# Attention and a feed-forward layer on one core: the V product cut into two column halves, W turned later, the first max rows sent earlier

**Profile.** One profiled execution on the slowest core, in us unless ns is written; L12 is line 12 of the kernel. 1 busy time (PEld: TensorE's weight loads), 2 busy tenths in 40 slices (PEclk: granted clock), 3 DMA queues, 4 the chain that ended last, 5 costly groups with the idle time before them and its releaser, 6 DMA issues.

```text
span 440.4 us, 7395 instructions
## 1 busy us (share of the span) xinstructions
PE 400.5 (91%) x2237; PEld 158.8 (36%) x2237; DVE 350.3 (80%) x414; ACT 297.5 (68%) x580; POOL 42.8 (10%) x88
## 2 busy tenths in 40 slices
PE   4399299999999999999969999999999999999954
PEld 3144133333333333333323333333333333454423
DVE  4399388889888989888857898889898887756666
ACT  3400177878788888888857887888888787556561
POOL 9510000000000000000000000000000000022321
PEclk9999999999999999999979999999999999999996
DMA  4467120002001100110021000100000000000020
GB/s 125 87 207 228 49 70 19 1 15 70 17 0 29 63 11 1 35 62 5 0 60 45 4 0 25 62 15 1 1 2 3 0 4 0 3 0 1 0 72 25
DMA packets 9790, 15.64 MB, mean 36 GB/s; under 512 B 1497, under 2 KB 6489, under 8 KB 9305
## 3 DMA queue, kind: packets, MB, share of 16 engines
q1 hardware_dynamic: 9272, 14.88, 11.3%
q10 hardware_dynamic: 480, 0.26, 0.3%
HBM read 8.59 MB, written 5.24 MB: 31 GB/s over the span
## 4 chain that ended last, share of the span: by engine, by line
PE 84%; DVE 6%; DMA 3%; ACT 2%; issue 2%; ACTq 2%; POOL 0%; POOLq 0%; SPq 0%; DVEq 0%
PE max_ps L404 32%; PE ring_ps L433 29%; PE ring_ps L422 17%; DVE neg_max L774 3%; PE max_ps L452 2%; DMA q_stack<-max_turned 2%; ACTq L646 2%; ACT probs L728 1%; PE ring_ps L413 1%; PE max_ps L493 1%; PE max_ps L484 1%; DMA x_sb<-in_L_attn_inputs_dram 1%; PE max_ps L476 1%; PE ring_ps L476 0%; DVE qk_parts L862 0%
## 5 line engine op out<-in xcount | busy, mean ns | idle before, releaser
L774 DVE TENSOR_REDUCE neg_max<-max_ps 128x1 f32<-128x1024 f32 x256 | 301.6, 1220 | 59.6 <-PE max_ps L404 59.6
L728 ACT ACTIVATE probs<-ring_ps 128x512 f32<-128x512 f32 x512 | 268.6, 603 | 85.3 <-PE ring_ps L422 83.6
L422 PE MATMUL ring_ps<-q_stack,k_stack 64*128 64x512 f32 x512 | 206.5, 471 | 0.5
L404 PE MATMUL max_ps<-k_stack,q_stack 62*128 62x512 f32 x512 | 175.6, 464 | 21.4 <-DMA q_stack<-max_turned 7.8
L433 PE MATMUL ring_ps<-probs,v_aug 128*32 128x512 f32 x1024 | 137.9, 611 | 0.0
L404 PEld LDWEIGHTS max_ps<-k_stack,q_stack 62*128 62x128 f32 x512 | 82.5, 199 | 149.7 <-DVE neg_max L774 121.3
L422 PEld LDWEIGHTS ring_ps<-q_stack,k_stack 64*128 64x128 f32 x512 | 85.9, 187 | 54.3 <-ACT probs L728 47.2
L997 POOL TENSOR_TENSOR max_high<-neg_max,no_max 128x16 bf16<-128x16 f32 x16 | 3.5, 222 | 334.6 <-DVE neg_max L774 334.6
L433 PEld LDWEIGHTS ring_ps<-probs,v_aug 128*32 128x32 f32 x1024 | 20.2, 108 | 32.1 <-ACT probs L728 14.0
L674 ACT ACTIVATE max_turned<-ring_ps 32x128 fp32r<-32x128 f32 x16 | 4.3, 267 | 28.6 <-PE ring_ps L413 28.6
L1036 POOL TENSOR_TENSOR rstd<-var_eps,minus_half 128x4 f32<-128x4 f32 (+1 forms) x10 | 9.0, 899 | 41.5 <-DVE var_eps L831 41.5
(11 more groups left out here) (68 smaller groups left out, 124.3 us busy)
## 6 DMA issues: line engine op xcount, KB each, us to landing
k_stack<-k_parts SPq DMA_DIRECT2D x28, 128.0 KB
q_stack<-q_parts SPq DMA_DIRECT2D x28, 128.0 KB
k_parts<-qk_parts SPq DMA_DIRECT2D x4, 512.0 KB, 4.4
q_parts<-qk_parts SPq DMA_DIRECT2D x8, 256.0 KB, 4.8
x_sb<-in_L_attn_inputs_dram SPq DMA_DIRECT2D x4, 256.0 KB, 4.1
out_dram<-o_sb SPq DMA_DIRECT2D x3, 256.0 KB, 2.3
k_stack<-qk_parts SPq DMA_DIRECT2D x8, 64.0 KB
q_stack<-max_turned SPq DMA_DIRECT2D x32, 8.0 KB
```

What stands on the lines that cost most here:

```text
L404: mm = nc.tensor.matmul(max_ps[:, e % 2, half, :], q_stack[first:first + MAX_ROW, buf, tile // HS2, h % 2, tile % HS2 * P:(tile % HS2 + 1) ...
L422: nc.tensor.matmul(ring_ps[:, slot(fill_rank(0, u, last)), :], k_stack[at:at + ALL_ROWS, j % BUF, h % 2, tile * P:(tile + 1) * P].bitcast( ...
L728: nc.scalar.activation(probs[:, s % 2, SCORE_ORDER[h], :], ring_ps[:, slot(fill_rank(0, u, last)), :], ACT.Exp, scale=SCALE).then_inc(ring ...
L774: nc.vector.tensor_reduce(neg_max[:, tile // (NT // 2), column:column + 1], max_ps[:, e % 2, :, :].rearrange("p k t -> p (k t)"), AX.X, AL ...
```

**Starting point.**

| | before |
|---|---|
| time, median of 3 runs | 443.48 us (443.38 to 444.04) |
| the profiled execution: time, span | 442.26 us, 440.4 us |
| PE busy | 400.5 us (91%) |
| DVE busy, of it max reductions | 350.3 us (80%), 301.6 us in 256 |
| ACT busy, of it exponentials | 297.5 us (68%), 268.6 us in 512 |
| V product (L433), busy | 137.9 us in 1024 matmuls |
| max matmuls (L404), idle before them | 21.4 us |
| mean granted TensorE clock | 0.981 of full speed |

**Computes.**

```python
x4 = x.reshape(B, T, 16, 8).transpose(0, 2, 1, 3)
q, k, v = x4 * rotation[None, :, None, :], x4 * entangle[None, :, None, :], x4
weights = softmax(einsum('bhid,bhjd->bhij', q, k) / sqrt(8), axis=-1)
attn = einsum('bhij,bhjd->bhid', weights, v).transpose(0, 2, 1, 3).reshape(B, T, 128)
x = layernorm(x + attn)
x_prev = x shifted by one token, zero at the start
xr, xk = (mu * x + (1 - mu) * x_prev for mu in (mu_r, mu_k))
ffn = sigmoid(xr @ W_r.T) * (square(relu(xk @ W_k.T)) @ W_v.T)
out = layernorm(x + ffn)
```

**Patch.** The V product of a step is written in two halves of 256 columns: one behind each max unit. Behind unit 0 of step s comes the second half of the product of step s-2, behind unit 1 the first half of the product of step s-1; the product of the first key tile of a half stays whole, behind unit 1. Probabilities have three buffers in place of two, and the copy of the finished sums moves behind the second exponential of its step. The W are turned ahead of max unit 8 and not ahead of the first unit, into a ring bank. The first maxima are turned ahead of unit 18 and not 20, and SyncE sends them ahead of the loads of group 1 and the stores of batch 1. `o_sb` shares memory with `y_sb`.

```diff
+    QCOLS = BANK // 2
+    PROBS = 3
-        probs = sb("probs", [P, 2, GH, HALF], F32)
+        probs = sb("probs", [P, PROBS, GH, HALF], F32)
-        o_sb = sb("o_sb", [P, B * NT, C], F32)
+        o_sb = y_sb
...
+            sp.wait_ge(ring_drained, 1)
+            store_max_rows(0, 0)
+
             sp.wait_ge(parts_stored[0], 6 * 16)
...
-
-            sp.wait_ge(ring_drained, 1)
-            store_max_rows(0, 0)
...
-            def weigh(n, s, j, last=False):
+            def weigh(n, s, j, side_of, last=False):
                 tile = s % HS
+                if tile == 0 and side_of == 1:
+                    return
                 pe.wait_ge(ring_drained, fill_rank(n, GH * s + GH - 1, last) + 1)
+                columns_of = slice(0, BANK) if tile == 0 else slice(side_of * QCOLS, (side_of + 1) * QCOLS)
                 for h in range(GH):
-                    mm = nc.tensor.matmul(ring_ps[VW * h:VW * (h + 1), RING, :],
-                                          v_aug[:, j % BUF, tile, h, :], probs[:, s % 2, h, :],
-                                          start=(tile == 0), stop=(tile == HS - 1), tile_position=(0, VW * h))
-                mm.then_inc(pv_done, 1)
+                    mm = nc.tensor.matmul(ring_ps[VW * h:VW * (h + 1), RING, columns_of],
+                                          v_aug[:, j % BUF, tile, h, :], probs[:, (j + s) % PROBS, h, columns_of],
+                                          start=(tile == 0), stop=(tile == HS - 1 and side_of == 1),
+                                          tile_position=(0, VW * h))
+                if tile == 0 or side_of == 1:
+                    mm.then_inc(pv_done, 1)
...
-                    if s == 1:
-                        pe.wait_ge(v_staged, n + 1)
-                    if s % HS == 1 and not (first and s == 1):
-                        pe.wait_ge(acc_saved, 2 * n + s // HS)
-                    if s > 0:
-                        weigh(n, s - 1, j, last)
-                    elif not first:
-                        weigh(n - 1, STEPS - 1, j - 1)
+                        if part == 1 and s == 1:
+                            pe.wait_ge(v_staged, n + 1)
+                        if part == 1 and s % HS == 1 and not (first and s == 1):
+                            pe.wait_ge(acc_saved, 2 * n + s // HS)
+                        behind = s - 2 + part
+                        if behind >= 0:
+                            weigh(n, behind, j, 1 - part, last)
+                        elif not first:
+                            weigh(n - 1, STEPS + behind, j - 1, 1 - part)
...
-            pe.wait_ge(w_scaled, 2)
...
-                if e == UNITS * (LEAD - 1):
+                if e == 2 * GH:
+                    pe.wait_ge(high_set, FIRST)
+                    pe.wait_ge(low_set, FIRST)
+                    pe.wait_ge(w_landed, 3 * 16)
+                    for i in range(3):
+                        tr = nc.tensor.transpose(ring_ps[:, 1, i * P:(i + 1) * P], w_sb[:, i, :], ident[:, :])
+                    tr.then_inc(w_turned, 1)
+                if e == GUNITS // 2 + 2:
                     pe.wait_ge(max_split, SPLITS)
+                    turn_max(0, 0)
+                if e == UNITS * LEAD - 1:
                     pe.wait_ge(high_set, FIRST + 2)
-                    pe.wait_ge(low_set, FIRST)
                     pe.wait_ge(whole_set, 2)
-                    turn_max(0, 0)
+                    pe.wait_ge(w_scaled, 2)
...
-                    if not (first and s < 2):
-                        act.wait_ge(pv_done, STEPS * n + s - 1)
+                    if not (first and s < PROBS):
+                        act.wait_ge(pv_done, STEPS * n + s + 1 - PROBS)
...
-                        if s == 1 and h == 0 and not first:
+                        if s == 1 and h == 1 and not first:
                             save_sums(n - 1, 1)
-                        if s == HS + 1 and h == 0:
+                        if s == HS + 1 and h == 1:
                             save_sums(n, 0)
```

More of the change, by code:

```diff
@@ L393, in _ @@
                     tr.then_inc(x_turned, 1)
[L395 to L398, removed]
             def max_half(e, buf, half):
@@ L616, in _ @@
             group(NG - 1, (NG - 1) % BUF, 0, last=True)
-            weigh(NG - 1, STEPS - 1, (NG - 1) % BUF, last=True)
+            weigh(NG - 1, STEPS - 2, (NG - 1) % BUF, 1, last=True)
+            for side_of in range(2):
+                weigh(NG - 1, STEPS - 1, (NG - 1) % BUF, side_of, last=True)
             pe.wait_ge(early_scaled, 1)
@@ L661, in _ @@
                     turn_q_rows(h, a)
[L663 to L666, removed]
             act.wait_ge(x_turned, 2 * B)
@@ L671, in _ @@
                                      scale=columns[:, which:which + 1]).then_inc(whole_set, 1)
+            act.wait_ge(w_turned, 1)
+            nc.scalar.activation(w_T[:, 0:2, :].rearrange("p i c -> p (i c)"), ring_ps[:, 1, 0:2 * P], ACT.Identity)\
+                .then_inc(w_scaled, 1)
+            nc.scalar.activation(w_T[:, 2, :], ring_ps[:, 1, 2 * P:3 * P], ACT.Identity, scale=0.5).then_inc(w_scaled, 1)
             def copy_turned(half, rank):
@@ L712, in before_exponential, with group @@
                     take_gate(2)
-            def group(n, first=False, last=False):
+            def group(n, j, first=False, last=False):
                 for s in range(STEPS):
@@ L727, in group @@
                         act.wait_ge(ring_filled, fill_rank(n, u, last) + 1)
-                        nc.scalar.activation(probs[:, s % 2, SCORE_ORDER[h], :], ring_ps[:, slot(fill_rank(0, u, last)), :], ACT.Exp,
+                        nc.scalar.activation(probs[:, (j + s) % PROBS, SCORE_ORDER[h], :], ring_ps[:, slot(fill_rank(0, u, last)), :], ACT.Exp,
                                              scale=SCALE).then_inc(ring_drained, 1)
-                        if s == 1 and h == 0 and not first:
+                        if s == 1 and h == 1 and not first:
                             save_sums(n - 1, 1)
-                        if s == HS + 1 and h == 0:
+                        if s == HS + 1 and h == 1:
                             save_sums(n, 0)
@@ L738, in _ @@
             copy_turned(0, 0)
-            group(0, first=True)
+            group(0, 0, first=True)
             with act.Fori(0, (NG - 2) // BUF) as k:
                 for j in range(1, BUF + 1):
-                    group(k * BUF + j)
-            group(NG - 1, last=True)
+                    group(k * BUF + j, j)
+            group(NG - 1, (NG - 1) % BUF, last=True)
             save_sums(NG - 1, 1)
```

**Predicted.** VectorE's reductions set the 2.61 us step before; after the change TensorE would bound it at about 2.48 us. 443.5 - 14 (steps) - 3 (start) + 1.5 (last steps) = 428; stated as 427 us, range 417 to 437.

**Outcome.** Run time went down by 0.68%.

The changed kernel took 440.23 us (median of 5 runs, 439.56 to 441.52), the kernel before 443.48 us in the same comparison. The ratio is 0.9932, 95% interval 0.9911 to 0.9953: 0.7% faster, a gain of some 3 us. 427 us had been forecast, a gain of some 16.

A forecast was written before the change was run, and what follows sets the result against it.

The forecast's parts named there:

- the danger: SyncE's queue at the start: with the first max rows sent first, the rest moves back and group 0's second max rows wait.
- a landing near 72: Group 0's second max rows, behind the next load's issues to 69.8 us, land near 72 us; second half began near 74 to 75.
- The 3 us expected from the start: Group 0 starts some 10 us earlier, but its second max rows come late, so only some 3 us of gain remain.
- the chance of 0.92 for "faster": Chance given that the changed kernel is faster than the kernel before: 0.92, against 0.05 for slower.
- the "same" that had been given 0.03: Chance given that the changed kernel takes the same time as the kernel before: 0.03.
- 0.66 us of fill and 0.56 us for half a product: TensorE per max unit in the middle steps: 1.23 us together, just above a reduction's 1.18, so a step takes about 2.48 us.
- 14 us for the steps: Gain over about 109 steps that have max units and follow the start, 0.13 us each.
- a fixed part of 0.13 us: Estimated part of a whole V product's 1.00 us on TensorE that does not halve when the product is cut.
- The other side: If a half product takes 0.66 us or more, no gain per step; with late rows and tail, about 446 us.
- the forecast had ScalarE off the path: In the steps, the lag of half a step and three buffers keep ScalarE off the path that bounds them.
- 1.5 us of loss: In the last 11 steps, without max units, the doubled fixed cost of the cut V product loses 1.5 us.

**Why the prediction was wrong.**

**The main cause of the small gain.** The change's new sending order costs more than it gives. With the first max rows sent first, the load of group 1, the stores of batch 1 and the load of group 2 all move back, and group 0's second max rows, which are sent behind that load, land at 81.55 us, 9.81 us after the first of their two transfers was issued; TensorE and VectorE stand for 16 us. That wait takes back the 9 us that the earlier start of group 0 gave, and most of what the cut V product gave. With only the load of each group moved behind those rows, the changed kernel took 422.35 us in place of 440.23. With only the first rows put back behind the stores it took 430.85 us. With the first rows alone sent earlier in the kernel before, whose V product is whole, the time rose from 442.59 to 453.67 us.

**The step that failed.** The forecast had seen the danger and followed the queue to its end: a load of group 1 from about 39.5 us on, the stores landed 22.9 us later, 7.4 us for the issues of the next load, 69.8 us, then "a landing near 72". The first part held: the rows were issued at 71.0 us. The last term did not. It priced the landing of the second rows at about 2 us, as for an empty queue, though these rows were the last of a queue into which 1 MB of loads had just been put (eight transfers of 128 KB). The kernel before had shown that very price in the same situation: its first max rows, issued behind loads and stores, took 8.82 us to land. That row was read as a wait that the change removes, and not as the price of whatever small transfer is last. The 3 us expected from the start became a loss: the second half of group 0 began at 81.60 us, against 75.36 before, which is 6.2 us later. That is 9 of the 13 us by which 427 missed. With it went the chance of 0.92 for "faster": 0.7% is nearer to the "same" that had been given 0.03.

The Trainium skill, DMA: Bandwidth & Descriptors, section "Queues, rings and completion order", states that on each DMA engine the descriptors of a queue are consumed in ring order. The runs here agree: from the start of their issue the rows took 10.6 us behind the load, and less than 3 us with the load behind them. In the changed kernel the DMA engines still moved 37 to 55 GB/s in each 2 us from 72 to 80 us, and nothing from 81 us on, so the rows landed with the last of the load. The engines were busy for only 12 to 14% of that time; what makes a load trail off so slowly was not tried.

**What held: the V product.** The forecast was 0.66 us of fill and 0.56 us for half a product, 1.23 us a unit and 2.48 us a step (twice 1.23 is 2.46, by which its 14 us for the steps would be 16). The trace has 0.66 and 0.57, 1.23 and 2.46. The half product rested on a fixed part of 0.13 us for which no row was given; it came out as 0.14 (2 times 0.57 less 1.00), so that this term held is in part luck. The other side, a half product of 0.66 us or more and a time of about 446 us, did not come about; its 446 cannot be worked out from the terms given there. That the split pays is shown by the run with the first rows sent behind the stores again: its group 0 starts when it does in the kernel before (52.61 and 52.48 us), and it is 11.7 us faster (442.59 to 430.85), the loss at the end included.

**What was off in size there.** 14 us were expected from 109 steps at 0.13 us. Measured between GpSimd's splits of the maxima, which come once per half group, 13 half groups gained 11.1 us, or 0.107 a step. Eight steps saved 8 times 0.15 us (2.61 to 2.46), but a usual half group went only from 21.22 to 20.37 us. The missing 0.35 us lie where the finished sums are copied, once per half: the forecast had ScalarE off the path, and there it is on it. Timeline of the kernel after around one such copy, where L693 is the copy and L433 at 512 columns the whole product of the first key tile, which waits for it:

```profile
107.25 0.49 PE L401 MATMUL max_ps<-k_stack,q_stack 62*128 62x512 f32 x1
...
107.53 0.61 ACT L693 ACTIVATE attn_T<-ring_ps 128x512 f32 x1
...
108.19 1.07 PE L433 MATMUL ring_ps<-probs,v_aug 128*32 128x512 f32 x8 [0.21 <-ACT attn_T L693]
...
109.95 2.36 DVE L787 TENSOR_REDUCE neg_max<-max_ps 128x1 f32<-128x1024 f32 x2 [0.71 <-PE max_ps L401]
...
111.36 0.49 PE L401 MATMUL max_ps<-k_stack,q_stack 62*128 62x512 f32 x1
```

From 107.25 to 111.36 us three units take 4.11 us in place of 3 times 1.23 = 3.69, so 0.42 us are lost per half group. In the kernel before, whose copy stands behind the first exponential of its step, the step around the same copy takes 2.67 us (99.61 to 102.28), 0.06 more than a plain one:

```profile
99.61 0.49 PE L404 MATMUL max_ps<-k_stack,q_stack 62*128 62x512 f32 x1
...
100.64 0.59 ACT L680 ACTIVATE attn_T<-ring_ps 128x512 f32 x1
...
102.28 0.49 PE L404 MATMUL max_ps<-k_stack,q_stack 62*128 62x512 f32 x1
```

The forecast had no term for this. The turning of the maxima takes 0.26 us on TensorE in both kernels and makes no difference. No run moved the copy alone, so that its new place causes the loss is not shown.

**The last group.** 1.5 us of loss were forecast for the steps that have no max units, where the split can only add its fixed cost. From GpSimd's last split of the maxima to the end it is 69.3 us before and 72.2 after, 2.9 us. The doubled product is 2 times 0.57 against 1.00 us, 0.14 a step, some 1.5 us over 11 steps. Some 0.3 us beside that lie at the very end, where TensorE's last V products take 1.50 us (24 half matmuls, as the second halves lag) in place of 1.06 (8 whole ones); what makes the rest was not tried.

With the three sizes put right (428 us was the forecast's sum, 9 for the second rows, 3 for the steps, 1.4 for the end) 428 + 9 + 3 + 1.4 gives about 441 us.

**What to carry to other kernels.**

When a transfer is moved forward in an in-order queue, walk the queue on to the next small transfer that the engines wait for, and price its landing by a row of a transfer in the same place (last behind bulk), not by the price in an empty queue. Small transfers with a deadline belong ahead of bulk loads that are needed much later: here the load of group 2 was issued by 70.9 us and first needed at about 116 us, when that group's first max unit runs, and moving it behind the 16 KB of max rows was worth 17.9 us. Where one engine's long block makes another stand idle, cutting the block between the other's units can be priced well from the rows, half of the streaming part plus the fixed part; the unit came out at 1.23 us, as forecast. What depends on the finished block, here the copy of the sums, needs a term of its own.

**What the runs showed of the hardware.**

VectorE's reductions take 1.23 us apiece when each waits for its fill (four in 4.92 us) and 2.35 or 2.36 us for two when the second input is already there, so back-to-back reductions overlap by about 0.1 us. A gap can cost more than its idle time. After the 16 us wait the first two units of the changed kernel take 3.91 us (81.60 to 85.51) in place of 2 times 1.23, and the first max matmul 0.79 us in place of 0.49. The granted clock, at full speed (2.4 GHz) from 45 to 60 us, is 0.50, which is 1.2 GHz, from 68 to 85 us, while TensorE stands idle (from 65.6 us) and for two units behind that. From 85.2 us on it is full again, so its mean from 82 to 87 us is 0.70. The windows of the kernel after (us, busy of each engine, clock, DMA share, GB/s) show it.

```profile
45.00:60.00 15.00, 14.79 (x106) 5.87 (x108) 13.15 (x12) 11.85 (x23) 0.97 (x4) 1.00 0.57 184
62.00:82.00 20.00, 4.00 (x38) 1.60 (x40) 4.26 (x4) 3.54 (x7) 0.00 (x0) 0.65 0.18 55
82.00:87.00 5.00, 5.00 (x38) 1.70 (x38) 3.17 (x3) 3.05 (x6) 0.00 (x0) 0.70 0.00 0
```

But the granted clock is not shown to be what slows these matmuls. At group 0's start the first ones take 0.76 to 0.79 us as well, at a granted clock of 1.00: in the kernel before at 52.48 us, and in the changed kernel at 43.83 us, after only 0.21 us of idle time, where the next follows 0.56 us later and not 0.34 us as in a plain step. In the run with the load moved behind the second rows the granted clock was 0.50 there, and they took the same 0.76 and 0.79 us. So a granted clock of 1.00 does not say that the matmuls ran at their fastest; that is read from their rows. What slowed them at group 0's start was not tried.
